# Opening of an attention and MLP block: modulation columns, order of loads, splitting of weights, place of the gates

**Profile.** The page is one execution under the profiler, slowest core; times in us unless marked ns, Lnnn a source line. Parts: engine busy times, 40 slices in busy tenths (PEclk is TensorE's granted clock), DMA queues, the critical chain, the costliest instruction groups (busy, mean ns, idle before and its releaser), DMA issues. The chain is left out here.

```text
span 1081.0 us, 16684 instructions
## 1 busy us (share of the span) xinstructions
PE 1035.6 (96%) x5668; PEld 800.9 (74%) x5668; DVE 833.9 (77%) x1547; ACT 528.6 (49%) x886; POOL 229.6 (21%) x193
## 2 busy tenths in 40 slices
PE   3998999999999999999999999999999999999993
PEld 2776777878777877557787877877878878778882
DVE  4655887888788768679868878878878779788785
ACT  4535463525342544465565464464554654654542
POOL 0000201200120012335511321312312313214222
PEclk9999999999999999999999999999999999999997
DMA  9514302412221214345300030110210210201103
GB/s 346 218 50 138 127 24 94 147 59 99 88 79 66 92 73 143 108 166 176 103 7 34 1 128 2 53 75 1 90 39 1 87 40 0 88 1 36 54 1 127
DMA packets 29897, 88.11 MB, mean 82 GB/s; under 512 B 5236, under 2 KB 6644, under 8 KB 24312
## 3 DMA queue, kind: packets, MB, share of 16 engines
q1 hardware_dynamic: 26840, 72.22, 19.9%
q10 hardware_dynamic: 1968, 7.56, 1.8%
q0 software_dynamic: 1008, 7.34, 1.6%
HBM read 64.48 MB, written 22.63 MB: 81 GB/s over the span
## 5 line engine op out<-in xcount | busy, mean ns | idle before, releaser
L1821 DVE SCALAR_TENSOR_TENSOR acc<-bank,scale,acc 128x512 f32<-128x512 f32 x528 | 369.7, 745 | 106.5 <-PE bank L114 92.3
L114 PE MATMUL bank<-h_hi,gu_w 128*128 128x512 f32 x704 | 283.8, 403 | 1.8 <-DVE acc L1821 1.1
L114 PE MATMUL bank<-h_lo,gu_w 128*128 128x512 f32 x704 | 276.8, 393 | 0.0
L114 PE MATMUL bank<-down_w,hid_hi 128*128 128x512 f32 x704 | 217.4, 390 | 1.5 <-POOL hid_lo L1602 1.4
L1602 POOL TENSOR_TENSOR hid_lo<-gate,hid_hi 128x512 fp32r<-128x512 f32 x88 | 114.2, 1297 | 405.7 <-ACT hid_hi L1664 405.7
L114 PEld LDWEIGHTS bank<-h_hi,gu_w 128*128 128x128 f32 x704 | 131.9, 187 | 43.2 <-ACT h_full L1640 10.0
L114 PEld LDWEIGHTS bank<-down_w,hid_hi 128*128 128x128 f32 x704 | 131.7, 188 | 32.4 <-POOL hid_lo L1602 2.0
L114 PEld LDWEIGHTS bank<-h_lo,gu_w 128*128 128x128 f32 x704 | 132.2, 188 | 29.6 <-issue 0.2
L1664 ACT ACTIVATE hid_hi<-gate 128x512 fp32r<-128x512 f32 x88 | 55.7, 633 | 173.0 <-DVE gate L1804 173.0
L114 PE MATMUL bank<-down_w,hid_lo 128*128 128x512 f32 x352 | 139.0, 395 | 0.0
L1695 ACT ACTIVATE acc<-bank,scale 128x512 f32<-128x512 f32 x176 | 110.9, 682 | 8.0 <-PE bank L114 5.9
(11 more groups left out here) (186 smaller groups left out, 1599.5 us busy)
## 6 DMA issues: line engine op xcount, KB each, us to landing
x_in<-x_after_attention SPq DMA_DIRECT2D x8, 1028.0 KB, 4.8
x_res<-x_after_attention SPq DMA_DIRECT2D x8, 1028.0 KB, 6.4
x_in<-in_x SPq DMA_DIRECT2D x8, 1024.0 KB, 5.1
x<-in_x SPq DMA_DIRECT2D x7, 1024.0 KB, 5.4
out<-o_sb POOLq DMA_DIRECT2D x7, 1024.0 KB, 9.0
words<-in_gu_down_words SPq DMA_DIRECT2D x22, 256.0 KB, 2.7
gate_up_values<-words SPq DMA_DIRECT2D x22, 256.0 KB, 2.1
gu_w<-gate_up_values SPq DMA_DIRECT2D x11, 512.0 KB, 8.0
```

The lines of the kernel that those rows point to most:

```text
L114: last = nc.tensor.matmul(out, stationary, moving, start=start_first and i == 0, stop=stop_last and i == len(parts) - 1)
L1821: nc.vector.scalar_tensor_tensor(acc[s][u][:], part[(2 * g + u) % 4][:], scale[:, u, f, g:g + 1], acc[s][u][:], ALU.mult, ALU.add).then_in ...
```

**Old kernel.**

| | us |
|---|---|
| median of 3 runs | 1083.79 |
| lowest, highest | 1081.37, 1083.88 |
| profiled execution: its own time, its span | 1082.66, 1081.0 |
| PE busy (share of the span) | 1035.6 (96%) |
| DVE busy | 833.9 (77%) |
| ACT busy | 528.6 (49%) |
| GpSimd (POOL) busy | 229.6 (21%) |

**Task.**

```python
mod = (silu(c) @ wmod).reshape(4, 6, 1, -1)
sa, ca, ga, sb, cb, gb = (mod[:, i] for i in range(6))
ga = (2 * (ga >= 0) - 1) * maximum(abs(ga), 0.25)      # gb in the same way
h = layernorm(x) * (1 + ca) + sa
Q, K, V = heads(h @ wq.T + bq), heads(h @ wk.T + bk), heads(h @ wv.T + bv)
Q, K = elu(Q) + 1, elu(K) + 1
KV = einsum('bhsd,bhse->bhde', K, V)
out = einsum('bhsd,bhde->bhse', Q, KV) / (einsum('bhsd,bhd->bhs', Q, K.sum(-2)) + 1e-8)
x = x + ga * (out @ wo.T + bo)
h = layernorm(x) * (1 + cb) + sb
gate, up = split(h @ w_gu.T)
y = (silu(gate) * up) @ w_down.T
x = x + gb * y / sqrt(mean(y * y) + 1e-6)
```

**Change tried.** Six things are altered in the first batch. The shift and scale columns are made directly: each 128x128 block of wmod is the stationary operand, silu(c) the moving one, accumulated over four pieces, each of which has its own semaphore; only the gates' sections still go through rows. SyncE issues almost all loads, with the key weights in four pieces, the rest of the constants and the late biases later, and four of wmod's six sections after them, in front of the MLP's shifts, words and scales, as before. ACT rounds the key weights by piece, each followed by that piece's modulation, and GpSimd subtracts the low parts; ACT also rounds the value and query weights by piece. DVE normalizes two of the first four tiles. ACT copies the gates' sums out of PSUM, and DVE's other gate steps move from behind the bias of the second half's tile 0 to the end of the first half, behind the last splitting of h. The query products of the first half use other banks, with matching waits. take_scales and its place in DVE's order are not touched.

```diff
     spread = (banks[7], banks[5])
-    row_banks = ((den, banks[7]), (banks[5], banks[7]), (banks[5], banks[7]))
+    row_banks = (banks[5], banks[7])
     col_banks = (prod[1], turn[0])
+    opening_q_banks = (banks[2], banks[6], banks[3], banks[6])
     first_q_banks = (banks[5], banks[7], banks[6], banks[5])
     def q_bank(b, j, k):
-        return first_q_banks[k] if isinstance(b, int) and (b, j) == (0, 1) else q_banks[k]
+        if b == 0:
+            return (opening_q_banks, first_q_banks)[j][k]
+        return q_banks[k]
     last_den = banks[4]
...
                          ).then_inc(ga_loaded, 16)
-        def load_wmod(part, sections):
-            for k in range(KC):
-                s = slice(sections[0] * D, (sections[1] + 1) * D)
-                sp.dma_start(wmod_sb[:, k, s], wmod[k * P:(k + 1) * P, s]).then_inc(wmod_loaded[part], 16)
+        def load_raw(i, w):
+            sp.dma_start(raw[i][:], w.rearrange("(k p) n -> p k n", p=P)).then_inc(raw_loaded[i], 16)
         sp.dma_start(c_sb[:], c_t).then_inc(c_loaded, 16)
         load_x(0, 0)
-        load_wmod(0, (0, 1))
-        for i, w in enumerate((wk_t, wv_t, wq_t)):
-            sp.dma_start(raw[i][:], w.rearrange("(k p) n -> p k n", p=P)).then_inc(raw_loaded[i], 16)
+        for k in range(KC):
+            sp.dma_start(wmod_sb[:, k, 0:2 * D], wmod[k * P:(k + 1) * P, 0:2 * D]).then_inc(wmod_first[k], 16)
+        for c in range(KC):
+            sp.dma_start(raw[0][:, c, :], wk_t[c * P:(c + 1) * P, :]).then_inc(wk_loaded[c], 16)
+        sp.dma_start(bk_all[:], bk.squeeze(0).partition_broadcast(P)).then_inc(bk_loaded, 16)
+        load_raw(1, wv_t)
         load_x(0, 1)
-        load_wmod(1, (2, 5))
+        sp.dma_start(const_sb[:, P:C_END], consts[:, P:C_END]).then_inc(consts_loaded, 16)
+        load_raw(2, wq_t)
+        sp.dma_start(bv_all[:], bv.partition_broadcast(P)).then_inc(late_loaded, 16)
+        sp.dma_start(wo_sb[:], wo_t.rearrange("(k p) n -> p k n", p=P)).then_inc(late_loaded, 16)
+        sp.dma_start(bo_all[:], bo.partition_broadcast(P)).then_inc(late_loaded, 16)
+        for k in range(KC):
+            sp.dma_start(wmod_sb[:, k, 2 * D:6 * D], wmod[k * P:(k + 1) * P, 2 * D:6 * D]).then_inc(wmod_loaded, 16)
         def load_unit(u):
...
             nc.gpsimd.memset(v_sb[i][:, :, DK:VW], 1.0).then_inc(ones_set, 1)
+        for c in range(KC):
+            pool.wait_ge(wk_hi_ready, c + 1)
+            nc.gpsimd.tensor_tensor(wk[1][:, c, :], raw[0][:, c, :], wk[0][:, c, :].bitcast(F32),
+                                    ALU.subtract).then_inc(wk_lo_ready, 1)
         pool.wait_ge(late_loaded, 48)
...
             act.wait_ge(raw_loaded[i], 16)
-            nc.scalar.activation(weights[name][0][:], raw[i][:], ACT.Copy).then_inc(hi_ready, 1)
-        act.dma_start(const_sb[:], consts).then_inc(consts_loaded, 16)
-        act.dma_start(bk_all[:], bk.squeeze(0).partition_broadcast(P)).then_inc(bk_loaded, 16)
+            for c in range(KC):
+                nc.scalar.activation(weights[name][0][:, c, :], raw[i][:, c, :], ACT.Copy).then_inc(hi_ready, 1)
+        def copy_gates():
+            act.wait_ge(gates_summed, 1)
+            act.wait_ge(wv_lo_ready, KC)
+            for half, src in enumerate(row_banks):
+                nc.scalar.activation(gate_raw[:, half * D:(half + 1) * D], src[0:BATCH, :], ACT.Copy
+                                     ).then_inc(gates_copied, 1)
+        act.dma_start(const_sb[:, 0:P], consts[:, 0:P]).then_inc(consts_loaded, 16)
         act.dma_start(bq_sb[:], bq).then_inc(bq_loaded, 16)
...
                              ).then_inc(small_ready, 1)
-        for t in range(TT):
+        for t in FIRST_BY_ACT:
             normalize(0, 0, t)
-        act.dma_start(bv_all[:], bv.partition_broadcast(P)).then_inc(late_loaded, 16)
-        act.dma_start(wo_sb[:], wo_t.rearrange("(k p) n -> p k n", p=P)).then_inc(late_loaded, 16)
-        act.dma_start(bo_all[:], bo.partition_broadcast(P)).then_inc(late_loaded, 16)
-        split_weights(0, "wk")
+        for c in range(KC):
+            act.wait_ge(wk_loaded[c], 16)
+            nc.scalar.activation(wk[0][:, c, :], raw[0][:, c, :], ACT.Copy).then_inc(wk_hi_ready, 1)
+            modulate(0, 0, c)
         split_weights(1, "wv")
-        for c in range(KC):
-            modulate(0, 0, c)
         act.wait_ge(small_ready, 1)
...
                         modulate(*following(b, j), c) if next_in else then["modulate"](c)
+                    if e is None and j == 0:
+                        copy_gates()
             if b is None:
...
             nc.vector.tensor_copy(kv_t[:], source[:]).then_inc(kv_t_ready, 1)
-        gates = Steps(dve, gate_steps, 5)
-        def take_rows(i):
-            dve.wait_ge(rows_done, 2 * (i + 1))
-            wait(dve, cols_done, i - 1)
-            if i == 1:
-                dve.wait_ge(wv_lo_ready, KC)
-            nc.vector.tensor_copy(mod_rows[i % 2][:, 0:D], row_banks[i][0][:]).then_inc(rows_ready, 1)
-            nc.vector.tensor_copy(mod_rows[i % 2][:, D:2 * D], row_banks[i][1][:]).then_inc(rows_ready, 1)
+        gates = Steps(dve, gate_steps, 3)
+        def take_rows():
+            dve.wait_ge(rows_done, 2)
+            for half, src in enumerate(row_banks):
+                nc.vector.tensor_copy(mod_rows[:, half * D:(half + 1) * D], src[:]).then_inc(rows_ready, 1)
         def take_cols(i):
...
             g = gate_raw
-            dve.wait_ge(gates_summed, 1)
-            dve.wait_ge(lo_ready, 2)
-            for half, src in enumerate(row_banks[2]):
-                gates.link(nc.vector.tensor_copy(g[:, half * D:(half + 1) * D], src[0:BATCH, :]))
+            dve.wait_ge(gates_copied, 2)
+            dve.wait_ge(lo_ready, 1)
             gates.link(nc.vector.scalar_tensor_tensor(gate_rows, g, -1.0, g, ALU.mult, ALU.max))
...
         normalization(0, ("x",))
-        take_rows(0)
-        split_weights(0, "wk")
+        dve.wait_ge(norm_ready, 1)
+        for t in FIRST_BY_VECTOR:
+            nc.vector.tensor_scalar(x_in[0][:, t, :], x_in[0][:, t, :], pair[:, TT + t, 0:1], pair[:, TT + t, 1:2],
+                                    ALU.mult, ALU.add).then_inc(xn_ready, 1)
         take_cols(0)
...
             split_h(0, 0, c)
-        dve.wait_ge(hi_ready, 2)
         for c in range(KC):
+            dve.wait_ge(hi_ready, c + 1)
             nc.vector.tensor_tensor(wv[1][:, c, :], raw[1][:, c, :], wv[0][:, c, :].bitcast(F32),
...
                     bias_k(b, j, t)
-                    if e is None and j == 1 and t == 0:
-                        make_gates()
                     if (b, j, t) in unit_at:
...
                         finish_kv(b)
-                    if e is None and j == 0 and k == 0:
-                        take_rows(1)
                     if e is None and j == 1 and k == 2:
...
                         take_cols(1)
-                        take_rows(2)
+                        take_rows()
                     if e is not None and k + 2 < KC:
...
                 splits.end()
+                if e is None and j == 0:
+                    make_gates()
                 if j == JB - 1 and e is not None:
...
             elif not first and j > 0:
-                pe.wait_ge(q_ready, pb * NC + (pj + 1) * KC)
-            if first:
-                pe.wait_ge(lo_ready, 1)
+                pe.wait_ge(q_ready, pb * NC + (pj + 1) * KC - 1)
             def products(w, into, c):
...
                     pe.wait_ge(h_ready, b * NC + j * KC + c + 1)
+                if first:
+                    pe.wait_ge(wk_lo_ready, c + 1)
             def v_bank():
...
                     pe.wait_ge(gates_ready, 1)
-            elif k == 1:
+            elif k == 1 and (b, j) != (0, 0) or k == 2 and (b, j) == (0, 0):
                 pe.wait_ge(v_ready, b * NT + (j + 1) * TT)
             elif k == 3:
-                pe.wait_ge(q_ready, n - 2)
+                pe.wait_ge(q_ready, n - 1 if (b, j) == (0, 0) else n - 2)
             parts = []
...
                 last_times_m(1, t)
-        def mod_rows_product(i):
-            if i > 0:
-                pe.wait_ge(rows_ready, 2 * i)
-            pe.wait_ge(wmod_loaded[min(i, 1)], 16 * KC)
-            for into, section in zip(row_banks[i], PAIRS[i]):
+        def mod_rows_product():
+            for into, section in zip(row_banks, GATE_SECTIONS):
                 for k in range(KC):
...
         quadrants_of = const_sb[:, C_ROW:C_END]
-        def turn_mod(i):
-            pe.wait_ge(rows_ready, 2 * (i + 1))
-            for c in range(2 * KC):
-                last = nc.tensor.matmul(col_banks[i][:, c * BATCH:(c + 1) * BATCH], mod_rows[i % 2][:, c * P:(c + 1) * P],
-                                        quadrants_of, start=True, stop=True)
+        def mod_cols_product(i):
+            for k in range(KC):
+                if i == 0:
+                    pe.wait_ge(wmod_first[k], 16)
+                elif k == 0:
```

(42 more changed lines are left out.)

**Predicted.** PE was taken to bound nearly the whole span, so only its waits in the first 90 us could be won. Gates 5.0, opening 0.5, slow clock -1.7 and relaxed wait 0.3 gave 4.1 us: 1079.5 us, from 1074 to 1083.

**After the run.** Run time went up by 0.71%.

The changed kernel takes 1091.05 us (1089.8 to 1092.05) where the kernel before takes 1083.84 us: a ratio of 1.0071 with a 95% interval of 1.0053 to 1.0089. It is slower, by about 7.2 us. Its profiled execution took 1090.99 us, with a span of 1089.3 us.

The account below looks back on a forecast made before the run.

Parts of the forecast that it names:

- The opening: Before the first keys: direct columns, shared normalization and GpSimd's low parts end them about 4.5 us earlier; 0.5 us counted.
- The hold by the scales: Before tile 3: scales land at about 41 us, PE stands still 4 to 5 us, then slow clock costs 1.7 us.
- later scales and a longer stop at the gates: Strongest way to a loss: scales land 3 us later, gate steps hold PE 3 us longer; 1086 us; slower at 0.07.
- The gates: PE's wait for the second bias: 4.0 us of stop plus 1.7 of low clock, less 0.7 remaining, wins 5.0 us.
- The relaxed wait on the query products: A small separate term of the sum: a relaxed wait wins 0.3 us.

**Why the prediction was wrong.**

**The main cause was not in the sum.** The kernel became slower because the second set of columns, the MLP's shift and scale, is made by 32 small products in one block, and the clock fell inside that block. The forecast of 4 us gained had no term for it, as if 32 products with 4 moving columns cost what the row product and the turning product had. They took 10.9 us in one block against 1.9 + 1.8 us, and left the clock low for the query product after them. From the block's start to the third query product PE needed 18.3 us in the changed kernel; from the row product's start to the same place it had needed 8.4 us. With that set alone made by rows again the kernel took 1082.7 us, against 1091.05 with all of the change and 1083.3 before: that set accounts for about 8 us, more than the whole loss of 7.2.

**What the 10 us are.** The code's 32 products are 64 records, each of which loads 128 columns of weights for 4 columns of data. PE and its weight loads were busy all the time (10.70 of 10.70 us). At the high clock the records start 0.112 us apart, as those of the turning product did, so 64 records need 7.2 us where the 16 records of the turning product had needed 1.8. The price per record was there in the trace of before; the count of records was not taken. The Trainium skill, "TensorE: Matmul & The Clock Gate", section "Back-to-back issue gap", says that in a stream the spacing is set by the weight load and the matmul together; the trace agrees so far that neither had a gap in the block. Then, after some 3 us of the block, the granted clock fell from 1.00 to 0.50, the records were 0.213 us apart, and the clock came back only after the query product, which took 5.4 us in place of 2.9. With the same products spread between large ones the clock stayed at 1.00 and the kernel took 1085.6 us: by the traces 6.6 of the 10 us are the clock and 3.5 us the work.

**The opening came later, not earlier.** The step was that direct columns, made while wmod's pieces land, would end the first keys 4.5 us earlier, with 0.5 us of it counted. The last of those pieces landed at 11.9 us, but the product did not keep up with them. It began early (8.16 us, where the row product had begun at 14.38) and took 13.8 us, its 64 records 0.213 us apart, the pace of the low clock. So the columns were ready at 22 us, as before (21.5), and the second tile's keys began 3.9 us later. Of that, 2.9 us are DVE and GpSimd holding each other up: ACT rounds key piece c only ahead of modulation c, so three of GpSimd's four subtractions fall on the splitting of h, where DVE's casts took 1.38 and 1.50 us in place of 0.42. With the rounding of all pieces ahead of the modulation they took 0.42 us again and the kernel 1088.3 us, 2.8 us less. The Trainium skill, "SBUF — State Buffer", section "SBUF: two separate sides", describes a port pair which the two engines share and which one of them holds for a whole instruction while the other waits; these rows agree with it, with GpSimd at 1.61 us for each subtraction beside DVE and 1.24 us alone. The last 1.0 us was read from rows and not isolated: the splitting of h begins 0.7 us later than before (23.81 us against 23.07).

**The hold by the scales never came into play.** The forecast said that PE would stand still behind the conversion of the MLP's scales, which land at about 41 us, and charged 1.7 us of low clock for it. They did land at 41.5 us, but the opening was 4 us late and DVE reached them at 45.7 us. With both sets of columns by rows and the key rounding first, DVE reached them just as they landed. Whether they would hold a faster opening stays open. Nor was the loss the one that the forecast had named as possible, later scales and a longer stop at the gates: the scales were on time, and the stop was 0.3 us above its estimate.

**The gates were right in size.** Moving the gate steps was to win 5.0 us: a stop of 4.0 us and 1.7 us of low clock behind it, less 0.7 us of stop that stays. By the two timelines PE's delay shrinks from 13.7 us at the second half's start to 8.8 us at its fourth tile, 4.8 us. The stop went from 3.98 to 1.03 us and the low clock after it is gone. Not all of this is due to the place: with the gate steps put back where they were, the stop was 2.56 us, the clock stayed high and the kernel took 2.3 us more, so 1.4 us of the stop, and probably the low clock too, are due to the copies' move to ACT. The relaxed wait on the query products gave the 0.3 us that it was to give: PE's delay goes from 14.0 to 13.7 us there.

**The sum that holds**: 4.0 (opening) + 10.0 (second set) - 0.3 (relaxed wait) - 4.8 (gates) = 8.9 us by PE's starts, of which 8.3 us are left at the end of the span and 7.2 us in the medians. With both sets by rows and the key rounding first, the kernel took 1078.1 us where before took 1083.5 us, a ratio of 0.995 (0.9934 to 0.9967): the gates' gain without the two losses.

**What to carry to other kernels.**

Price a new product by its records in a trace of the same shape, and take their spacing from their starts, since a stretch's count includes records that only reach into it. Here a product with 4 moving columns was two records of 0.112 us each, with the weight loads busy throughout, and 32 such products in a row cost more than a wide product, copies and a turn. Look at what stands behind such a block as well, since the granted clock may be lower there; spreading small products between large ones kept it up here. When work is handed from VectorE to GpSimd, place it where VectorE waits: beside VectorE's casts the subtractions made the kernel 2.8 us slower than while it was idle.

**What the runs showed of the hardware.**

In the changed kernel PE was busy without a gap before the granted clock fell at about 60 us: a busy engine is no sign that the clock stays up. When it falls differs between executions: the same block of 64 records took 10.88, 9.45 and 11.23 us in the three kernels that make it in one block, with the same two spacings. Yet with the gate steps at their old place the clock stayed at 1.00 through a stop of 2.56 us, while in the kernel before it had a mean of 0.56 after a stop of 3.98 us.

In the first 22 us the granted clock reads 1.00, but the records of the same small product are 0.213 us apart, the spacing that they have at 0.50 later (11 records in 2 us in both stretches, with those that only reach into them). The windows of the changed kernel:

```profile
16.00:18.00 2.00, 2.00 (x11) 2.00 (x11) 0.00 (x0) 0.00 (x0) 0.03 (x1) 1.00 1.09 432
...
62.00:64.00 2.00, 2.00 (x11) 2.00 (x11) 0.00 (x0) 0.00 (x0) 0.00 (x0) 0.50 0.02 4
```

So in these traces the column is no guide at the start of an execution; the pace of a known instruction is a better one.
